# First attention layer: 64-row score matmuls of two heads at a time, work ordered by pairs of key tiles, twelve of sixteen key tiles split

## The chip, the cores and the metric

The kernel runs on the 8 cores of one Trainium2 chip; each core computes one of the 8 batch entries, with no exchange between cores. The time is device microseconds of the slowest core.

## What is computed

Per core x is 2048 rows (nodes) by 256 features, and adj a symmetric 2048 x 2048 matrix of 0 and 1. All in float32:

```
layer 0: q, k, v = x Wq^T + bq, ...   4 heads of 64 features
         s = clip(q k^T / 8, -10, 10);  s = -10 where adj == 0
         for each chunk of 256 keys:  o += softmax(s over that chunk) v
         y = layernorm(o Wo^T + bo + x) * gamma + beta;  x1 = layernorm(x + y)
layer 1: h = x1 W;  e = leaky_relu(s1_i + s2_j) - 1e9 (1 - adj)
         out = layernorm(x1 + softmax(e over all keys) h)
```

Layer 0 normalises its softmax over each chunk of 256 keys by itself, and sums the 8 chunks' results.

## The kernel before

Queries are worked in 4 blocks of 512, keys in 16 tiles of 128, two tiles to a chunk. A core goes through three stages: projections (xT, q, k, v for four blocks), the attention of layer 0 (`attend`, four query blocks), and layer 1 (`gat`). The stage that the diff rewrites is the second.

**A step** of the attention is one head and one chunk for one query block: 32 steps a block (`STEPS`), 128 in all, heads outermost. In a step:

- TensorE makes scores in PSUM `S` (L1172), two tiles by 512 queries. float32 accuracy comes from float16 value and remainder: K1 holds, for a head, the value of k in 64 rows and its remainder in the other 64, K2 the same with halves exchanged, Q value and remainder of q. So a tile's score is two matmuls of 128 rows, by K1 and by K2. K2 is filled by DMA from K1 (`swap_k` on SyncE's queue, eight transfers).
- VectorE clips `S` against `limit`, the mask made of adj, into `probs` (L793; four slots).
- ScalarE takes exp in place (L578), 1024 elements for each partition.
- For *split* tiles the value of probs is read as its upper 16 bits (bfloat16), and the remainder is made as float16 in `prest`, by VectorE (L800, first tile of chunks 0, 3, 6) or GpSimd (L430, second tile of chunks 0, 1, 3, 4, 6, 7). The product of a split tile is three 16-bit matmuls for each 128 queries (L1198 to L1200); that of a *whole* tile one float32 matmul, recorded as two (L1202). Nine tiles of sixteen are split.
- Products go to PSUM `O` (two banks), 64 columns and the sum of probs in a 65th. VectorE takes the reciprocal of the sum (L812) and scales (L827), GpSimd adds the result to `ctxs` (L424).

The products of a step are issued `LAG` = 3 steps behind its scores. Each engine's program is a fixed list in this order: every step's instructions, and at set steps the pieces of other work: projection and two layer norms of the block before (`pe_mix`, `dve_mix`, `pool_mix`), transposes of the next block's adjacency (`ADJ_STEPS`; TensorE into PSUM `C`, ScalarE into `limit`), and the mask of layer 1 (`MASK_STEPS`). Semaphores alone tie the engines; each waits in its own order. GpSimd's queue also issues the loads of adj, SyncE's all other transfers.

In the projections, `qk_value` (ScalarE, L566) reads q or k from PSUM with four operations of 64 rows by 512, and `qk_rest` (VectorE, L768) makes the remainder with four of the same size; `xT_rest` (L758) then frees the way for the next block's matmuls (L1128).

Of the kernel before, what the change touches and what calls it, by code (L numbers as in the profile page):

```python
# [29 lines left out]
P = 128  # L30
# [4 lines left out]
def adj_resnorm_kernel(nc, x, adj, Wq, bq, Wk, bk, Wv, bv, Wo, bo, gamma, beta, W1, a1, out):  # L35
# [23 lines left out]
    DVE_REST = (0, 3, 6)  # L59
    POOL_REST = (0, 1, 3, 4, 6, 7)  # L60
    SPLIT_TILES = sorted([KT * j for j in DVE_REST] + [KT * j + 1 for j in POOL_REST])
    OSB = 3
    LAG = 3
# [8 lines left out]
    with ExitStack() as ctx:  # L72
# [3 lines left out]
        def sem(name):  # L76
# [12 lines left out]
        probs = sb("probs", [P, 4, KT, BLK], F32)  # L89
        prest = sb("prest", [P, 8, BLK], F16)  # L90
        g_prest = prest[:, :, :].rearrange("p (k i) c -> p k i c", i=KT)
# [11 lines left out]

        osb = sb("osb", [P, OSB, NT, DH], F32)
        rz = sb("rz", [P, 2, NT], F32)
# [9 lines left out]

        s12 = sb("s12", [P, MT, 2], F32)
# [15 lines left out]
        k1f = K1[:, :, :].rearrange("p a b -> p (a b)").bitcast(F32)  # L132
        k2f = K2[:, :, :].rearrange("p a b -> p (a b)").bitcast(F32)
        s1row = k1f[:, 0:2 * BLK].rearrange("p (i q) -> p i q", i=2)
        gprobs = [probs[:, i, :, :] for i in range(4)]
        gprobs += [k1f[:, (2 + 2 * i) * BLK:(4 + 2 * i) * BLK].rearrange("p (i c) -> p i c", i=KT) for i in range(3)]
        gprobs += [k2f[:, 4 * BLK:6 * BLK].rearrange("p (i c) -> p i c", i=KT)]
        GP = len(gprobs)
        GR = 4
        run = k2f[:, 0:BLK]  # L140
        ones = k2f[:, BLK:BLK + P]
        onesb = k2f[:, BLK + P:BLK + P + P // 2].bitcast(BF16)
        s1diag = k2f[:, 2 * BLK:3 * BLK].rearrange("p (t c) -> p t c", t=NT)
        mdiag = k2f[:, 3 * BLK:4 * BLK].bitcast(BF16).rearrange("p (i t c) -> p i t c", i=2, t=NT)


        pbf = probs[:, :, :, :].rearrange("p s i c -> p (s i c)").bitcast(BF16).rearrange(
            "p (s i c two) -> p s i c two", s=4, i=KT, two=2)[:, :, :, :, 1]
# [19 lines left out]
        O = ctx.enter_context(nc.psum_tensor("O", [P, 2, BLK], F32))  # L168
        C = ctx.enter_context(nc.psum_tensor("C", [P, 2, BLK], F32))
        Sf = S[:, :, :, :].rearrange("p a b c -> p (a b) c")  # L170
        Cb = C[:, :, :].rearrange("p a c -> p (a c)").bitcast(BF16).rearrange("p (a c) -> p a c", a=2)
        Cn = C[:, :, :].rearrange("p a c -> p (a c)").rearrange("p (t f) -> p t f", t=NT)

# [10 lines left out]
        k_swapped, v_made, v_ones = sem("k_swapped"), sem("v_made"), sem("v_ones")  # L184
# [28 lines left out]
                      q_split, k_split, v_made, x1T_split, h_read, acc_read, v_split, pv_done, k_swapped)  # L213
# [24 lines left out]
        def g_rest(eng, k, done):  # L238

            eng.wait_ge(g_exped, k + 1)  # L240
            if k >= GR:
                wait_used(eng, k - GR)
            eng.tensor_tensor(g_prest[:, k % GR, :, :], gprobs[k % GP], g_hi(k), ALU.subtract).then_inc(done, 1)  # L243
# [8 lines left out]

        def adj_stage(n, t, m):
# [4 lines left out]
            return slot[:, m % (MT // 2) * P:(m % (MT // 2) + 1) * P]  # L258

# [8 lines left out]
        def rest_slot(s, i):  # L268

            return s % 4 + 4 * i  # L270

        def adds(t):

            return t // CH * (CH - 1) + max(t % CH - 1, 0)

        def rests(t, chunks):

            return t // CH * len(chunks) + sum(j <= t % CH for j in chunks)
# [17 lines left out]
        ADJ_STEPS = (15, 16, 17, 18, 22, 23, 24, 25)  # L296
        LIMIT_AT = [((), ()), ((), ()), ((), (0, 1)), ((2, 3), (4, 5, 6, 7))]
        MASK_STEPS = (5, 7, 8, 9, 10, 12, 13, 20)
        Y_STEPS = (17, 19, 20, 21)

        @block.sync
        def _(sp):
# [28 lines left out]
            halves = (slice(0, 64), slice(64, 128))  # L331

# [5 lines left out]
            def swap_k(n):  # L338
# [1060 lines left out]
```

## Time and profile before

| what | us |
|---|---|
| median of 3 runs (range) | 549.26 (548.69 to 553.57) |
| profiled execution, its own time | 547.32 |
| its span, slowest core | 545.5 |
| spans of the 8 cores | 540.3 to 545.5 |

| engine, whole span | busy us | share |
|---|---|---|
| TensorE matmul | 484.2 | 89% |
| VectorE | 451.6 | 83% |
| TensorE weight load | 371.2 | 68% |
| ScalarE | 362.2 | 66% |
| GpSimd | 327.9 | 60% |

Busy time is the union of an engine's instructions. A matmul's record includes its way through the array, so in a dense stream the distance between starts, not the duration, is its cost. "Idle before" is the time in which the engine had nothing running before instructions of a group, with what ended it.

### The profile page before, as it was taken

The page shows a single profiled execution, that of the slowest core. Times are in us where ns is not written, and L with a number is a line of the kernel's source. Part 1 is how long each engine was busy: PE and PEld are TensorE (multiplying, and loading weights), DVE is VectorE, ACT ScalarE, POOL GpSimd, SP SyncE. Part 2 cuts the span into 40 slices and gives each one's busy share as a digit, 9 for nine tenths or more (in the row PEclk, how much of TensorE's full clock was granted, in tenths as well). Part 3 has the DMA queues.
Part 4 walks back from the last instruction along what each step waited for, and adds up shares of the span by engine and source line. Part 5 has one row for each costly group of instructions (what it writes and reads, how often), then busy time and mean ns, then how long its engine had stood idle before and what let it go on. Part 6 is the DMA issues. An engine that isn't in the chain of part 4 may idle for free.

```text
span 545.5 us, 11939 instructions; the slowest of 8 cores (540.3 to 545.5 us)
## 1 busy us (share of the span) xinstructions
PE 484.2 (89%) x4808; PEld 371.2 (68%) x4808; DVE 451.6 (83%) x810; ACT 362.2 (66%) x449; POOL 327.9 (60%) x356
## 2 busy tenths in 40 slices
PE   4999799999999998999799999988245999999993
PEld 3556477788878876887677886776221777777773
DVE  2588899989999999999989999988888779784623
ACT  3578744885778874779576777455258686969750
POOL 0234574767887968879667879965103455545560
PEclk9999999999999999999799999999565899999998
DMA  6995991000000025004110000020000000100002
GB/s 187 136 159 120 174 154 40 2 1 2 1 3 1 3 78 78 2 2 56 24 49 32 2 1 2 1 79 1 39 0 0 2 1 1 40 0 20 22 1 77
DMA packets 19414, 21.73 MB, mean 40 GB/s; under 512 B 1440, under 2 KB 17824, under 8 KB 19360
## 3 DMA queue, kind: packets, MB, share of 16 engines
q0 software_dynamic: 7488, 8.39, 11.2%
q1 hardware_dynamic: 11872, 12.59, 8.4%
q8 instruction: 38, 0.62, 0.5%
q14 instruction: 16, 0.13, 0.1%
HBM read 23.07 MB, written 2.10 MB: 46 GB/s over the span
## 4 chain that ended last, share of the span: by engine, by line
PE 53%; DVE 26%; issue 8%; ACT 7%; DMA 4%; POOL 2%; SPq 1%; POOLq 0%; ACTq 0%; DVEq 0%
PE S L1172 10%; DVE probs L793 9%; PE O L1202 9%; PE S L1292 5%; PE S L1291 5%; PE S L1293 5%; PE S L1128 4%; DVE prest L800 3%; PE O L1269 3%; PE O L1271 3%; DVE osb L827 3%; DMA K<-K 2%; ACT Q L566 2%; ACT probs L578 2%; PE C L1128 2%
## 5 line engine op out<-in xcount | busy, mean ns | idle before, releaser
L578 ACT ACTIVATE probs<-probs,lift 128x1024 f32<-128x1024 f32 x128 | 146.6, 1147 | 92.4 <-DVE probs L793 91.3
L793 DVE SCALAR_TENSOR_TENSOR probs<-S,limit 128x1024 f32<-128x1024 f32 x128 | 155.4, 1215 | 8.2 <-PE S L1172 7.7
L430 POOL TENSOR_TENSOR prest<-probs 128x512 f16<-128x512 f32 x96 | 104.7, 1091 | 59.3 <-ACT probs L578 59.1
L1172 PE MATMUL S<-Q,K 128*128 128x512 f16 x512 | 132.1, 381 | 3.5 <-DVE probs L793 2.2
L1202 PEld LDWEIGHTS O<-V,probs 128*128 128x128 f32 x896 | 124.0, 192 | 14.8 <-POOL prest L430 4.0
L1202 PE MATMUL O<-V,probs 128*128 128x65 f32 x896 | 127.2, 276 | 1.9 <-POOL prest L430 1.1
L424 POOL TENSOR_TENSOR ctxs<-ctxs,osb 128x256 f32<-128x256 f32 x112 | 89.6, 800 | 7.7 <-DVE osb L827 5.1
L1198 PE MATMUL O<-V,probs 128*128 128x65 f16 x576 | 77.7, 194 | 6.5 <-DVE osb L827 5.3
L1199 PE MATMUL O<-V,probs 128*128 128x64 f16 x576 | 78.1, 195 | 0.0
L1200 PE MATMUL O<-V,prest 128*128 128x65 f16 x576 | 77.2, 193 | 0.0
L1198 PEld LDWEIGHTS O<-V,probs 128*128 128x128 bf16 x576 | 65.4, 117 | 14.0 <-DVE prest L800 4.4
L1293 PE MATMUL S<-V,prest 128*128 128x257 f16 x256 | 70.2, 274 | 0.0
L1172 PEld LDWEIGHTS S<-Q,K 128*128 128x128 f16 x512 | 44.7, 99 | 37.1 <-DVE probs L793 3.0
L243 POOL TENSOR_TENSOR prest<-probs 128x1024 f16<-128x1024 f32 x16 | 30.3, 1893 | 54.1 <-ACT probs L680 54.1
L1199 PEld LDWEIGHTS O<-V,probs 128*128 128x128 bf16 x576 | 54.5, 98 | 4.7
L800 DVE TENSOR_TENSOR prest<-probs 128x512 f16<-128x512 f32 x48 | 55.0, 1146 | 1.8 <-ACT probs L578 1.8
L1200 PEld LDWEIGHTS O<-V,prest 128*128 128x128 f16 x576 | 54.8, 99 | 0.0
L827 DVE TENSOR_TENSOR osb<-O,rz 128x256 f32<-128x256 f32 x112 | 47.5, 424 | 3.8
L243 POOL TENSOR_TENSOR prest<-K 128x1024 f16<-128x1024 f32 x16 | 30.3, 1893 | 26.0 <-ACT K L680 26.0
L1292 PE MATMUL S<-V,probs 128*128 128x256 f16 x128 | 35.9, 281 | 0.0
L604 ACT ACTIVATE limit<-limit,floor 128x1024 bf16<-128x1024 bf16 x32 | 35.9, 1135 | 0.0
L1291 PE MATMUL S<-V,probs 128*128 128x257 f16 x128 | 35.7, 279 | 0.0
(154 smaller groups left out, 909.7 us busy)
## 6 DMA issues: line engine op xcount, KB each, us to landing
limit<-adj POOLq DMA_DIRECT2D x12, 512.0 KB, 17.5
xin<-x SPq DMA_DIRECT2D x5, 512.0 KB, 4.5
K<-K SPq DMA_DIRECT2D x8, 256.0 KB, 6.2
Q<-x1t SPq DMA_DIRECT2D x4, 512.0 KB, 3.2
out<-x1t SPq DMA_DIRECT2D x3, 512.0 KB, 3.0
probs<-x SPq DMA_DIRECT2D x2, 512.0 KB, 12.1
Q<-adj POOLq DMA_DIRECT2D x4, 256.0 KB, 6.3
x1t<-x SPq DMA_DIRECT2D x1, 512.0 KB, 9.8
```

The costliest lines, as they stand in the source:

```text
L424: pool.tensor_tensor(dst, dst, osb[:, t % OSB, :, :], ALU.add).then_inc(summed, 1)
L430: pool.tensor_tensor(prest[:, rest_slot(s, 1), :], probs[:, s % 4, 1, :], pbf[:, s % 4, 1, :], ALU.subtract).then_inc(pool_rest_made, 1)
L578: act.activation(probs[:, s % 4, :, :], probs[:, s % 4, :, :], ACT.Exp, scale=1.0 / SC, bias=lift[:, 0:1]).then_inc(exped, 1)
L793: dve.scalar_tensor_tensor(probs[:, s % 4, :, :], S[:, s % 2, :, :], -CLIP, limit[:, j * KT:(j + 1) * KT, blk(n)], ALU.max, ALU.min).then_ ...
L800: dve.tensor_tensor(prest[:, rest_slot(s, 0), :], probs[:, s % 4, 0, :], pbf[:, s % 4, 0, :], ALU.subtract).then_inc(rest_made, 1)
L827: dve.tensor_tensor(dst, o_step(t)[0], rz[:, t % 2, :].unsqueeze(2).to_broadcast([P, NT, DH]), ALU.mult).then_inc(o_scaled, 1)
L1172: last = pe.matmul(S[:, s % 2, i, :], lhsT=K[:, h, m * P:(m + 1) * P], rhs=Q[:, n, h, :], start=r == 0, stop=r == 1)
L1198: pe.matmul(o, lhsT=hi, rhs=Vp[:, m, 0, h, :], start=i == 0, stop=False)
L1199: pe.matmul(o[:, 0:DH], lhsT=hi, rhs=Vp[:, m, 1, h, 0:DH], start=False, stop=False)
L1200: last = pe.matmul(o, lhsT=rest, rhs=Vp[:, m, 0, h, :], start=False, stop=i == KT - 1)
L1202: last = pe.matmul(o, lhsT=probs[:, s % 4, i, cols], rhs=V[:, m, h * DV:(h + 1) * DV], start=i == 0, stop=i == KT - 1)
L1293: last = pe.matmul(acc[:, 0:F + 1], lhsT=lo, rhs=Vg[:, m, 0, 0:F + 1], start=False, stop=end)
```

## The change

- **Scores.** K and Q now hold two heads on the 128 rows (64 each), value and remainder in separate arrays (`K[:, kind, o, :]`, `Q[:, n, kind*FT+o, :]`). A step is one key tile and two heads: three products (value by value, remainder by value, value by remainder) for each head, six matmuls of 64 rows and 512 columns, the two heads' alternating, each head in its own PSUM bank. K2 and the eight DMAs that filled it are gone. There are still 128 steps of 2 x 512 columns.
- **Order.** A unit is now a pair of key tiles (one chunk, two heads): both scores, then both heads' products of the pair two units behind (`LAG` = 2 pairs); reciprocal, scaling and addition are done for two heads at once, in 64 larger instructions each instead of 128. probs has six slots instead of four, the products three PSUM banks, one of which (`bank(v)` = 1) is used in every pair.
- **Split tiles.** Twelve: GpSimd makes the remainders of tiles 0, 2, 3, 4, 6, 8, 10, 11, 12, 14, VectorE those of 7 and 15, each for both heads at once (1024 elements). Whole are 1, 5, 9 and 13.
- **Other work in the attention** has one PSUM bank, `D`, after the first block, instead of two: the adjacency transposes, the transposes of `ctxs`, the projection (two tiles at a time) and the transpose of x1 (in two halves). Their places are renumbered by pairs.
- **Projections.** `qk_value` and `qk_rest` take two operations of 128 rows instead of four of 64.

```diff
-    DVE_REST = (0, 3, 6)
-    POOL_REST = (0, 1, 3, 4, 6, 7)
-    OSB = 3
-    LAG = 3
+    DVE_REST = (7, 15)
+    POOL_REST = (0, 2, 3, 4, 6, 8, 10, 11, 12, 14)
+    SPLIT_TILES = sorted(DVE_REST + POOL_REST)
+    OSB = 2
+    LAG = 2
+    SLOTS = 6
...
-        Q = sb("Q", [P, NB, H, BLK], F16)
-        K1 = sb("K1", [P, H, N], F16)
-        K2 = sb("K2", [P, H, N], F16)
+        Q = sb("Q", [P, NB, 2 * FT, BLK], F16)
+        K = sb("K", [P, 2, FT, N], F16)
...
-            def swap_k(n):
-
-                sp.wait_ge(k_split, n + 1 + AHEAD)
-                sp.wait_ge(k_swapped, n * 32 + AHEAD)
-                for i in range(2):
-                    sp.dma_start(K2[halves[i], :, blk(n)], K1[halves[1 - i], :, blk(n)]).then_inc(k_swapped, 16)
...
+            def rest(t):
+
+                if tile(t) in POOL_REST:
+                    pool.wait_ge(exped, t + 1)
+                    pool.tensor_tensor(prest[:, t % SLOTS, :, :], probs[:, t % SLOTS, :, :], pbf[:, t % SLOTS, :, :],
+                                       ALU.subtract).then_inc(pool_rest_made, 1)
...
+                for u in range(SLOT):
+                    p = n * SLOT + u
+                    if p > 0:
+                        rest(2 * p - 1)
+                    if p > LAG:
+                        accumulate(p - LAG - 1)
...
+                    rest(2 * p)
...
                 for o in range(FT):
-                    for r in range(2):
-                        rr = slice(64 * r, 64 * r + 64)
-                        dst = Q[rr, n, 2 * o + r, :] if w == 0 else K1[rr, 2 * o + r, blk(n)]
-                        last = act.activation(dst, Sf[rr, 2 * w + o, :], ACT.Identity, bias=bqk[rr, w, o:o + 1])
+                    last = act.activation(qk_part(n, w, 0, o), Sf[:, 2 * w + o, :], ACT.Identity, bias=bqk[:, w, o:o + 1])
...
+                dve.scalar_tensor_tensor(probs[:, t % SLOTS, :, :], S[:, t % 2, :, :], -CLIP,
+                                         limit[:, tile(t), blk(n)].unsqueeze(1).to_broadcast([P, 2, BLK]),
+                                         ALU.max, ALU.min).then_inc(clipped, 1)
...
                 for u in range(SLOT):
                     p = n * SLOT + u
+                    if p > LAG:
+                        recip(p - LAG - 1)
+                        scale(p - LAG - 1)
...
+                    clip(n, 2 * u)
+                    clip(n, 2 * u + 1)
+                    if p > 0:
+                        rest(2 * p - 1)
...
+                if n > 0:
+                    pe.wait_ge(lim_made, n * 2 * NT + u)
...
-                for i in range(KT):
-                    m = j * KT + i
-                    for r, K in enumerate((K1, K2)):
-                        last = pe.matmul(S[:, s % 2, i, :], lhsT=K[:, h, m * P:(m + 1) * P], rhs=Q[:, n, h, :],
-                                         start=r == 0, stop=r == 1)
+                passes = ((0, 0), (1, 0), (0, 1))
+                for kk, qk in passes:
+                    for e in range(2):
+                        rows_e = slice(e * DH, (e + 1) * DH)
+                        last = pe.matmul(S[:, t % 2, e, :], lhsT=K[rows_e, kk, o, m * P:(m + 1) * P],
+                                         rhs=Q[rows_e, n, qk * FT + o, :],
+                                         start=(kk, qk) == passes[0], stop=(kk, qk) == passes[-1])
...
+                if x == 0:
+                    pe.wait_ge(exped, made)
+                    pe.wait_ge(rest_made, rests(made - 1, DVE_REST))
+                    pe.wait_ge(pool_rest_made, rests(made - 1, POOL_REST))
+                if v > 2:
+                    pe.wait_ge(o_scaled, v // 2 - 1 + x)
...
+                for u in range(SLOT):
+                    p = n * SLOT + u
+                    score(n, 2 * u, no_wait=p == 0)
...
+                    score(n, 2 * u + 1, no_wait=p == 0)
...
+                    if p >= LAG:
+                        pv(2 * (p - LAG))
+                        pv(2 * (p - LAG) + 1)
```

## Rows read from the trace of the kernel before

**Rows 1.** Busy time by stretch (PE, PEld, DVE, ACT, POOL), granted clock, DMA.

```profile
58.60:368.20 309.60, 295.32 (x3458) 235.42 (x3456) 292.64 (x513) 212.98 (x212) 236.93 (x257) 0.99 0.18 33
```

**Rows 2.** Who waited for whom, 58.6 to 368.2 us: total, times, longest.

```profile
ACT probs L578 <- DVE probs L793: 91.3, 91, 4.4
POOL prest L430 <- ACT probs L578: 59.1, 43, 6.0
```

**Rows 3.** The same view, TensorE's waits alone.

```profile
PE O L1198 <- DVE osb L827: 5.3, 3, 3.2
...
PE O L1202 <- POOL prest L430: 1.1, 3, 0.7
...
PE S L1172 <- DMA K<-K: 0.7, 1, 0.7
```

**Rows 4.** TensorE's timeline: start, duration, line, operation.

```profile
130.49 1.90 PE L1202 MATMUL O<-V,probs 128*128 128x65 f32 x16
132.22 1.03 PE L1172 MATMUL S<-Q,K 128*128 128x512 f16 x4
133.08 0.19 PE L1198 MATMUL O<-V,probs 128*128 128x65 f16 x1
...
133.81 1.02 PE L1172 MATMUL S<-Q,K 128*128 128x512 f16 x4
134.68 0.33 PE L1202 MATMUL O<-V,probs 128*128 128x65 f32 x2
...
135.96 0.63 PE L1213 MATMUL C<-ident,ctxs 128*128 128x128 f32 x4
```

**Rows 5.** VectorE's groups, 58.6 to 368.2 us: busy us, mean ns; idle before.

```profile
L800 DVE TENSOR_TENSOR prest<-probs 128x512 f16<-128x512 f32 x48 | 55.0, 1146 | 1.8 <-ACT probs L578 1.8
L827 DVE TENSOR_TENSOR osb<-O,rz 128x256 f32<-128x256 f32 x112 | 47.5, 424 | 3.8
L812 DVE RECIPROCAL rz<-O 128x4 f32<-128x4 f32 x128 | 22.1, 173 | 2.5 <-PE O L1202 1.2 <-PE O L1200 1.2
...
L851 DVE TENSOR_TENSOR cTl<-C,cTh 128x512 f16<-128x512 f32 x6 | 4.1, 680 | 0.0
```

**Rows 6.** VectorE's timeline: two remainders.

```profile
63.37 0.68 DVE L800 TENSOR_TENSOR prest<-probs 128x512 f16<-128x512 f32 x1
...
67.91 1.58 DVE L800 TENSOR_TENSOR prest<-probs 128x512 f16<-128x512 f32 x1
```

**Rows 7.** GpSimd's groups, whole span (all L430 and L424 are in the attention).

```profile
L430 POOL TENSOR_TENSOR prest<-probs 128x512 f16<-128x512 f32 x96 | 104.7, 1091 | 59.3 <-ACT probs L578 59.1
...
L424 POOL TENSOR_TENSOR ctxs<-ctxs,osb 128x256 f32<-128x256 f32 x112 | 89.6, 800 | 7.7 <-DVE osb L827 5.1
```

**Rows 8.** GpSimd's groups, whole span: larger operations of the same kind.

```profile
L243 POOL TENSOR_TENSOR prest<-probs 128x1024 f16<-128x1024 f32 x16 | 30.3, 1893 | 54.1 <-ACT probs L680 54.1
...
L440 POOL TENSOR_TENSOR x1t<-xin,rows 128x512 f32<-128x512 f32 x8 | 11.5, 1442 | 0.0
```

**Rows 9.** Chain of waits before the attention: start, duration, what (one round's).

```profile
34.77 2.76 PE S L1128 x12
...
37.56 0.68 ACT Q L566
...
41.12 0.76 DVE Q L768
...
43.43 1.24 DVE xTl L758
...
51.20 2.12 ACT limit L555 x2
...
59.71 11.16 DMA K<-K
```

**Rows 10.** Busy time by stretch: 10 us of the projections, columns as in rows 1.

```profile
34.00:44.00 10.00, 8.83 (x56) 5.54 (x56) 8.65 (x14) 6.49 (x10) 2.01 (x4) 1.00 0.75 171
```

More of the change, by code:

```diff
@@ L266, in n_whole, with tile, sub_head, bank @@
             return [t for t in range(NT) if n * NT + t not in SPLIT_TILES]
[L268 to L278, printed above, removed]
+        def tile(t):
+            return t % MT
+        def sub_head(v):
+            return (v + v // 2) % 2
+        def bank(v):
+            return ((0, 1), (2, 1))[v // 2 % 2][v % 2]
+        def pair_banks(p):
+            return R[:, p % 2:p % 2 + 2, :]
+        def adds(p):
+            return p // CH * (CH - 1) + max(p % CH - 1, 0)
+        def rests(t, tiles):
+            return sum(tile(x) in tiles for x in range(t + 1))
         def bcast(i):
@@ L518, in _ @@
                 attend(n, False)
-            if CH - 1 in POOL_REST:
-                rest(NB - 1, STEPS - 1)
-            for s in range(LAG + 1):
-                accumulate(NB - 1, STEPS + s - LAG - 1)
+            rest(TB - 1)
+            for p in range(TB // 2 - 3, TB // 2):
+                accumulate(p)
             for s in sorted(pool_mix):
-                if s not in Y_STEPS:
+                if s not in (9, 10, 11, 12):
                     pool_mix[s](NB - 1)
@@ L713, in _ @@
             normalise(1, NB - 1, 0, x1t)
-            x1T_value(NB - 1)
+            for h in range(2):
+                x1T_value(NB - 1, h)
             read_h(NB - 1)
@@ L1079, in _ @@
                 run_max(0, m)
-            x1T_rest(NB - 1)
+            for h in range(2):
+                x1T_rest(NB - 1, h)
             for m in range(7, early):
@@ L1159, in v, with score @@
                 last.then_inc(v_psum, 1)
-            def score(n, s, head=False):
+            def score(n, s, no_wait=False):
                 t = n * STEPS + s
-                h, j = s // CH, s % CH
-                if isinstance(n, int) and h == 0 and j * KT % NT == 0:
-                    pe.wait_ge(k_swapped, (j * KT // NT + 1) * 32 + AHEAD)
-                if not head:
+                m, o = tile(t), t % STEPS // MT
+                if n == 0 and o == 0 and m % NT == 0:
+                    pe.wait_ge(k_split, m // NT + 1 + AHEAD)
+                if not no_wait:
@@ L1238, in attend @@
             def attend(n, first):
-                for s in range(STEPS):
-                    if first and s == 1:
+                adj = FIRST_ADJ if first else ADJ
+                for u in range(SLOT):
+                    p = n * SLOT + u
+                    score(n, 2 * u, no_wait=p == 0)
+                    if first and u == 0:
                         pe.wait_ge(k_split, NB + AHEAD)
-                    score(n, s, head=first and s < 2)
-                    if first and s == LAG:
+                    score(n, 2 * u + 1, no_wait=p == 0)
+                    if first and u == LAG:
@@ L1259, in shift @@
+                    if not first and u in pe_mix:
+                        pe_mix[u](n - 1)
+                    if n < NB - 1 and u in adj:
+                        transpose_adj(n + 1, adj.index(u))
+                    if u == 12:
+                        mix_T(n, 0)
             def shift(k):
@@ L1344, in _ @@
                 attend(n, False)
-            for s in range(LAG):
-                pv(NB - 1, STEPS + s - LAG)
-            mix_T(NB - 1, 0)
+            for v in range(TB - 2 * LAG, TB):
+                pv(v)
             pe.wait_ge(w1_split, 1)
@@ L1354, in _ @@
                 gat_h(n)
-            x1T(NB - 1)
+            for h in range(2):
+                x1T(NB - 1, h)
             gat_h(NB - 1)
-            pe.wait_ge(o_scaled, TB)
+            pe.wait_ge(o_scaled, TB // 2)
             run_transpose(0)
```

432 lines of the change are left out of this document (216 added, 216 removed).

## The prediction

> **What bounds the kernel now.** I read the busy time by stretch first. The first layer's attention, from 58.6 to 368.2 us, is 309.6 us of a 545.5 us span, and TensorE is busy in 295.3 and VectorE in 292.6 of it, so both are at their limit, while GpSimd has 236.9 and ScalarE 213.0 [rows 1]. The waits there say the same from the other side: ScalarE waits 91 us for VectorE's clips and GpSimd 59 us for ScalarE's exponentials, so these two only follow; TensorE's longest wait is 5.3 us [rows 2, 3]. Busiest engine over stretch is 295.3 / 309.6 = 0.954, the efficiency that I carry over. Before the attention, the chain of waits is a ring of TensorE, ScalarE and VectorE [rows 9]. The rest of the kernel (second layer) is hardly touched.
>
> **TensorE, scores.** Four 512-column matmuls take 132.22 to 133.08 = 0.86 us for a step, 0.215 each [rows 4]; there are 128 such steps. The changed step has six matmuls of 64 rows for one key tile and two heads. Six one after another cost 1.29; if the two heads' matmuls, on the upper and lower half of the rows, run together, 0.645. No row shows a 64-row matmul. I take 0.645, because a pair fills the same 128 rows by 512 columns as one matmul of [rows 4]: 128 x (0.645 - 0.86) = -27.5 us. The other end is +55. The Trainium skill ("TensorE: Matmul & The Clock Gate", Part 3) says that matmuls in different row groups run concurrently, about 4 ns apart, which would make the step 0.66 us; nothing in the trace bears it out yet.
>
> **TensorE, products.** A step with both tiles whole lasts 132.22 - 130.49 = 1.73 us, with both split 133.81 - 133.08 = 0.73, with one of each 135.96 - 134.68 = 1.28 [rows 4]. Three, three and two of eight (both split, mixed, whole) give 9.49 us per head and block now. With twelve tiles split, four mixed and four split steps give 8.04. Sixteen times -1.45 is -23.2 us.
>
> **TensorE, going to and fro.** 64-row scores and 128-row products alternate, 128 changes in all. A 65-column matmul lasts 0.19 us, while 24 of them follow each other in 0.73, one each 0.03 [rows 4], so 0.16 us is in the pipe. If a change empties it, 128 x 0.16 = 20.5 us; if not, 0; I take 20.5 as the nearest row says how long emptying is. The Trainium skill ("TensorEngine Tiling (Array Packing)", Key Properties) has that a change of tiling mode drains TensorE, which speaks against this change; by it the term is kept. TensorE: 295.3 - 27.5 - 23.2 + 20.5 = 265.1 us (244.6 without the last).
>
> **VectorE.** Clips: as many, as large; the limit is read twice by a repeated stride, same element count, so 0. Rests: 48 of 512 elements cost 55.0 us [rows 5]. There will be 2 x 2 x 4 = 16 of 1024. One of 512 took 0.68 alone and 1.58 beside a GpSimd operation [rows 6]; doubled 1.36 to 3.16, at the mean 2.3: 36.7 us, -18.3 (-33 to -4). Reciprocals: 128 become 64, with 8 elements instead of 4; at 0.18 each 22.1 becomes 11.5, -10.6. Scalings: 54.3 us (128 of 0.424) become 64 of 512 elements; the PSUM subtraction of 512 takes 0.68 [rows 5], so 43.5, -10.8. VectorE: 292.6 - 39.7 = 252.9 us.
>
> **GpSimd.** Rests: 96 of 512 elements, 104.7 us, become 10 x 2 x 4 = 80 of 1024. The same subtraction of 1024 takes 1.893 in the second layer [rows 8]: 151.4 us, +46.7; the other end is twice the 1.091 that 512 cost here [rows 7], 174.6. Additions of a product: 112 at 0.80 = 89.6 [rows 7] become 56 of 512 elements at the 1.442 of the residual addition [rows 8]: 80.8, -8.8 (twice 0.80: no gain). GpSimd: 236.9 + 37.9 = 274.8 us (to 307 with both upper ends). ScalarE's exponentials keep number and size: 213.
>
> **Waits that are added.** The adjacency transposes share one bank after the first block, so each waits for ScalarE's reading of the one before. They stand a pair of key tiles apart; one copy is hidden behind such a pair (some 4.5 us), else 16 times its 1.06 us [rows 9] come. The second product of a pair always writes the same bank, so it waits for VectorE's scaling of the pair before it; queued behind it on TensorE are the next scores, for which VectorE's clips wait. Reciprocal and scaling are 0.86 us, TensorE has 1.3 of scores and 1.0 of the first product to do ahead of it: 1.4 us to spare, gone only where a rest or a layer-norm piece stands ahead. Two pairs of delay cover GpSimd's longer rest (1.9 against 1.0). No cost apart from the 0.954.
>
> **Moved.** The layer-norm steps, output transposes (one bank, x1 in halves) and masks keep their work but for two more small operations each on ScalarE and VectorE per block, under 0.3 us. The adjacency loads are the same eight issues on GpSimd's queue, two of them earlier. On SyncE's queue the eight swaps of K go, ahead of the W1 load and the residual loads, which start earlier. The chain shows 11.16 us of swap, yet TensorE waited 0.7 for it [rows 3, 9] with VectorE busy, so I count 0.7 as nothing.
>
> **Before the attention.** One round of the ring: matmuls 2.76, four ScalarE operations of 0.68, four VectorE ones of 0.75, and 1.24 [rows 9]. Operations of 64 rows by 512 become half as many of 128 rows by 512, at the same duration each: 2.9 us shorter. But TensorE is busy 8.83 of the 10 us [rows 10], so 1.1 of it comes through, and 3.5 over three rounds (0 if transfers hold it, 8.7 if TensorE's work moved aside).
>
> **Sum.** All three engines fall below 295; GpSimd is now the longest: 274.8 / 0.954 = 288.1 us, -21.5. With -3.5 that is -25.0. The profiled execution took 547.3 (span 545.5), so 522.3; the median of the runs shown is 1.9 above the profiled one, so 524, and for the pieces costed at nothing I say **525 us**.
>
> **Rivals.** (a) *The two heads' matmuls run one after another.* Place: the scores; price 1.29 us a step. TensorE is then 295.3 + 55.0 - 23.2 = 327.1, stretch 342.9, **579 us**, slower. For it: no row shows them together. Against: only the geometry. It decides from a step of 1.04 us, where TensorE (without emptying) is back at 295. (b) *They overlap in part*: a step stays at 0.86 and the pipe empties: TensorE 292.6, stretch 306.7, **543 us**. (c) *GpSimd becomes a worse bound*: 307 us of work, since it and VectorE hinder each other [rows 6], stretch 322, **558 us**. The Trainium skill ("SBUF — State Buffer", on the shared port pair) has it that a VectorE operation with two SBUF inputs and a GpSimd operation exclude each other for a whole instruction; the 1.58 beside the 0.68 agrees. Against it: VectorE does such rests 16 instead of 48 times. (d) *The stretch packs better*, with fewer instructions on VectorE: GpSimd works without a pause, stretch 275, so 547.3 - 34.6 - 3.5 + 1.9 = **511 us**; against it, TensorE and VectorE are within 10% of GpSimd, and all three wait for each other in order.
>
> **Chances.** The forecast 0.54 (its own range 513 to 537), (a) 0.12, (b) 0.12, (c) 0.10, (d) 0.12. Range 507 to 555: all of the forecast and (b), most of (d), half of (c). One per cent is 5.5 us, about what a measurement can tell from no change: faster (below 543.8) 0.54 + 0.12 + half of (b) = 0.72; within 0.06 + 0.04 of (c) = 0.10; slower 0.18.
>
> **What would show it.** Scores: six-matmul groups that last 0.65 us, starts of the two heads' matmuls a few ns apart; 1.29 is (a), 0.86 (b). Products 0.73 and 1.28 as now; the first product after scores late by up to 0.16. GpSimd's rests 1.9 us, its busy time near 275 of 288, and TensorE waiting for GpSimd's rests, which it now does for 1.1 us [rows 3]. VectorE near 253. The first score at about 55 instead of 58.7 us. Wrong would be: a low granted TensorE clock in the attention, or TensorE waiting long for scalings.

## The result, and the profile after

The changed kernel takes **553.88 us** (median; 549.61 to 569.37), against 549.07 us for the kernel before on the same chips: ratio **1.0068 [1.0047, 1.009]**. It is 0.7% slower where 4.4% faster was forecast. The medians cover all runs of either kernel, the ratio leaves out those in which one die was disturbed. The profiled execution took 552.79 us, with a span of 550.9 on core 4 (540.8 to 550.9 over the cores).

Busy time by stretch, first score to last product, columns as in [rows 1] (stretch, its length, then TensorE, its weight loads, VectorE, ScalarE, GpSimd, granted clock, DMA). First core 4, the slowest:

```profile
55.00:373.30 318.30, 282.93 (x3902) 207.09 (x3901) 275.03 (x354) 214.36 (x216) 273.44 (x185) 0.91 0.16 31
265.00:275.00 10.00, 5.13 (x70) 3.72 (x66) 9.93 (x13) 1.40 (x3) 7.08 (x7) 0.83 0.00 0
275.00:285.00 10.00, 8.79 (x66) 6.95 (x68) 5.75 (x9) 6.82 (x10) 6.86 (x4) 0.62 0.32 107
```

and core 2, one of the fastest:

```profile
51.10:361.40 310.30, 271.59 (x3901) 197.45 (x3901) 273.74 (x354) 213.96 (x216) 273.68 (x185) 0.94 0.16 30
```

The first score comes 3.6 us earlier, the tail behind the attention is as long as it was (177.6 us), so the loss is all in this stretch: 310 to 318 us on the eight cores, against 309.6 in [rows 1] (307 to 310 on the others of its cores). Every engine's busy time is below 283 us, and none of them fills the stretch: the busiest covers 282.9 / 318.3 = 0.89 of it, not 0.954. The granted clock is 0.91 to 0.94 here, where it was 0.99, so part of TensorE's 283 us is work at the lower of its two levels (1.2 GHz, not 2.4). The rest of the stretch is time in which TensorE stands: 318.3 - 282.9 = 35.4 us on core 4 and 38.7 on core 2, against 309.6 - 295.3 = 14.3 before and 288.1 - 265.1 = 23.0 in the forecast. Both parts are larger than forecast.

The groups of the same stretch (busy us, mean ns, idle before them):

```profile
L447 POOL TENSOR_TENSOR prest<-probs 128x1024 f16<-128x1024 f32 x80 | 156.5, 1964 | 28.9 <-ACT probs L596 28.8
L1240 PE MATMUL R<-V,probs 128*128 128x65 f16 x768 | 107.6, 201 | 23.2 <-DVE osb L846 14.1 <-issue 8.8 <-POOL prest L447 0.2
L1212 PE MATMUL S<-Q,K 64*128 64x512 f16 x768 | 103.1, 402 | 5.8 <-DVE probs L816 5.7
L824 DVE TENSOR_TENSOR prest<-probs 128x1024 f16<-128x1024 f32 x16 | 36.4, 2273 | 1.2 <-ACT probs L596 1.2
L831 DVE RECIPROCAL rz<-R 128x8 f32<-128x8 f32 x63 | 12.5, 198 | 22.2 <-PE R L1244 19.7 <-PE R L1242 2.5
L846 DVE TENSOR_TENSOR osb<-R,rz 128x512 f32<-128x512 f32 x55 | 38.0, 691 | 1.9
L866 DVE SCALAR_TENSOR_TENSOR nmr<-mv,rs 128x4 f32<-128x4 f32 x6 | 9.7, 1614 | 3.2 <-POOL rs L432 3.2
```

Who waited for whom there (total, times, longest):

```profile
PE R L1240 <- DVE osb L846: 14.1, 5, 4.7
PE R L1240 <- issue: 8.8, 3, 4.2
PE R L1159 <- DVE cTl L871: 6.3, 2, 3.8
PE R L1240 <- POOL prest L447: 0.2, 1, 0.2
```

TensorE hardly waits for GpSimd (0.2 us). It waits in a few long pieces for VectorE: 14.1 us for the scaling against 6.1 before (5.3 of it before L1198, [rows 3]), another 6.3 until VectorE has read the transposes of `ctxs` out of the one bank that the adjacency transposes need too, and 8.8 that the view can't name. VectorE's remainders are behind the 8.8 (shortest, median, longest ns, where in the span):

```profile
L824 DVE TENSOR_TENSOR prest<-probs x16: 1214/1862/6751, 76.4 to 364.9; 128x1024 f16<-128x1024 f32 x16
```

Sixteen equal instructions take from 1.2 to 6.75 us, and two of 6.7 to 6.9 us are on every core; the next longest is 2.4. Here is one of them, with GpSimd and TensorE around it, from the timeline (start, duration, line, operation, idle before); TensorE's products ahead of the scores left out:

```profile
221.91 1.91 POOL L447 TENSOR_TENSOR prest<-probs 128x1024 f16<-128x1024 f32 x1
...
223.09 6.70 DVE L824 TENSOR_TENSOR prest<-probs 128x1024 f16<-128x1024 f32 x1
...
223.77 1.27 POOL L441 TENSOR_TENSOR ctxs<-ctxs,osb 128x512 f32<-128x512 f32 x1
...
224.19 1.47 PE L1212 MATMUL S<-Q,K 64*128 64x512 f16 x12
...
225.00 1.26 POOL L462 TENSOR_TENSOR xin<-xin,rows 128x512 f32<-128x512 f32 x1
226.20 0.57 POOL L421 DMA_DIRECT2D WTl<-adj  x1
226.79 1.90 POOL L447 TENSOR_TENSOR prest<-probs 128x1024 f16<-128x1024 f32 x1
...
229.89 0.21 PE L1240 MATMUL R<-V,probs 128*128 128x65 f16 x1 [4.23 <-issue]
...
231.31 1.27 POOL L441 TENSOR_TENSOR ctxs<-ctxs,osb 128x512 f32<-128x512 f32 x1 [2.61 <-DVE osb L846]
```

GpSimd runs five instructions back to back from 221.91 to 228.69. VectorE's remainder, under way since 223.09, ends at 229.79: GpSimd's end plus 1.1 us, just under what it takes alone. TensorE finishes its scores at 225.66 and starts the next product 0.10 us after that end; the program has it wait there for this remainder (`rest_made`). All three waits that the view calls "issue", 8.8 us, end 0.10 us behind a VectorE remainder, on every core. The products then follow each other every 0.055 us instead of 0.03. At 265 to 275 us the same happens again (the second row of the stretch view: VectorE 9.93 of 10 us busy, TensorE 5.13), and the granted clock of the next 10 us is 0.62.

Not every remainder is kept out for so long. This one, on the same core, got in between two GpSimd instructions that follow each other without a pause, and the second of them took 2.27 us instead of its usual 1.27:

```profile
344.44 1.91 POOL L447 TENSOR_TENSOR prest<-probs 128x1024 f16<-128x1024 f32 x1
...
345.35 2.08 DVE L824 TENSOR_TENSOR prest<-probs 128x1024 f16<-128x1024 f32 x1
...
346.29 2.27 POOL L441 TENSOR_TENSOR ctxs<-ctxs,osb 128x512 f32<-128x512 f32 x1
```

The forecast's kernel steps themselves are in the timeline. Scores of two steps, then the mixed products of both heads:

```profile
150.58 1.47 PE L1212 MATMUL S<-Q,K 64*128 64x512 f16 x12
...
151.98 0.20 PE L1240 MATMUL R<-V,probs 128*128 128x65 f16 x1
...
154.72 0.38 PE L1167 MATMUL R<-WTh,cTh 128*128 128x256 f16 x2
```

Twelve score matmuls take 151.98 - 150.58 = 1.40 us, 0.70 a step where the kernel before has 0.86 [rows 4]; the two heads' matmuls start 3 to 4 ns apart, a pair every 0.216 us. The mixed products take 2.74 for two heads, 1.37 each.

### The profile page after: what moved, and what is told of

Same layout as the page of the kernel before. It is cut to its first block, busy times and chain, and to the rows that moved or that the text cites. A ratio compares the mean times of both kernels' runs of the same rounds, so it can differ in the third digit from the quotient of the medians.

```text
span 550.9 us, 12442 instructions; the slowest of 8 cores (540.8 to 550.9 us)
## 1 busy us (share of the span) xinstructions
PE 470.6 (85%) x5241; PEld 343.6 (62%) x5256; DVE 420.5 (76%) x638; ACT 351.1 (64%) x437; POOL 367.9 (67%) x293
## 4 chain that ended last, share of the span: by engine, by line
PE 51%; POOL 17%; DVE 15%; issue 11%; ACT 2%; DMA 2%; SPq 1%; POOLq 0%; ACTq 0%; DVEq 0%
POOL prest L447 7%; PE S L1212 7%; POOL ctxs L441 6%; PE R L1244 6%; PE S L1167 5%; PE S L1348 5%; PE S L1347 5%; PE S L1349 5%; DVE probs L816 4%; PE R L1327 3%; PE R L1325 2%; PE R L1167 2%; PE R L1240 2%; PE R L1242 2%; PE R L1241 2%
## 5 line engine op out<-in xcount | busy, mean ns | idle before, releaser
L447 POOL TENSOR_TENSOR prest<-probs 128x1024 f16<-128x1024 f32 x80 | 156.5, 1964 | 28.9 <-ACT probs L596 28.8
L1240 PE MATMUL R<-V,probs 128*128 128x65 f16 x768 | 107.6, 201 | 23.2 <-DVE osb L846 14.1
L1240 PEld LDWEIGHTS R<-V,probs 128*128 128x128 bf16 x768 | 89.5, 120 | 53.7 <-issue 32.0
L1212 PE MATMUL S<-Q,K 64*128 64x512 f16 x768 | 103.1, 402 | 5.8 <-DVE probs L816 5.7
L1241 PE MATMUL R<-V,probs 128*128 128x64 f16 x768 | 107.1, 201 | 0.0
L1242 PE MATMUL R<-V,prest 128*128 128x65 f16 x768 | 105.9, 198 | 0.0
L1244 PE MATMUL R<-V,probs 128*128 128x65 f32 x512 | 99.8, 308 | 0.0
L241 POOL TENSOR_TENSOR prest<-probs 128x1024 f16<-128x1024 f32 x24 | 45.4, 1893 | 64.4 <-ACT probs L707 64.4
L441 POOL TENSOR_TENSOR ctxs<-ctxs,osb 128x512 f32<-128x512 f32 x56 | 75.0, 1340 | 18.9 <-DVE osb L846 18.8
L1244 PEld LDWEIGHTS R<-V,probs 128*128 128x128 f32 x512 | 84.6, 208 | 0.0
L1242 PEld LDWEIGHTS R<-V,prest 128*128 128x128 f16 x768 | 76.4, 103 | 0.0
L1241 PEld LDWEIGHTS R<-V,probs 128*128 128x128 bf16 x768 | 76.3, 103 | 0.0
L846 DVE TENSOR_TENSOR osb<-R,rz 128x512 f32<-128x512 f32 x56 | 38.7, 691 | 1.9
```

Of the source, the lines that this page charges most:

```text
L441: pool.tensor_tensor(dst, dst, osb[:, p % OSB, :, :], ALU.add).then_inc(summed, 1)
L447: pool.tensor_tensor(prest[:, t % SLOTS, :, :], probs[:, t % SLOTS, :, :], pbf[:, t % SLOTS, :, :], ALU.subtract).then_inc(pool_rest_made, 1)
L1212: last = pe.matmul(S[:, t % 2, e, :], lhsT=K[rows_e, kk, o, m * P:(m + 1) * P], rhs=Q[rows_e, n, qk * FT + o, :], start=(kk, qk) == passes ...
L1240: pe.matmul(o, lhsT=hi, rhs=Vp[:, m, 0, h, :], start=i == 0, stop=False)
L1241: pe.matmul(o[:, 0:DH], lhsT=hi, rhs=Vp[:, m, 1, h, 0:DH], start=False, stop=False)
L1242: last = pe.matmul(o, lhsT=rest, rhs=Vp[:, m, 0, h, :], start=False, stop=i == KT - 1)
```

## The experiments

The first theory, S in the expectations, was that VectorE's remainders, which read two SBUF operands, are **kept out** while GpSimd's operations follow each other, and that TensorE stands behind them and falls to the lower clock. Its rivals: G, GpSimd is the limit by its own amount alone; T, TensorE's own work is; S2 (experiment 2), the remainders' own length hurts. Behind the first four runs came P, which makes a number of S: GpSimd's time and VectorE's two-input operations add up to one sum, whichever engine has them, and that sum sets the stretch. F and Q are about how long VectorE is kept out (F: by one GpSimd instruction at a time; Q: until GpSimd pauses), C is that the clock is a cost of its own. The stretches below are those of the eight cores. Ratios are to the kernel before.

**1. No remainder on VectorE.** Ten tiles split, all of them on GpSimd.

```diff
-    DVE_REST = (7, 15)
+    DVE_REST = ()
...
-                    pe.wait_ge(rest_made, rests(made - 1, DVE_REST))
```

> The changed kernel with tiles 7 and 15 whole: VectorE makes no remainders, ten tiles are split, GpSimd's list is untouched, TensorE has 17.6 us more (32 steps of 1.28 instead of 0.73 us). Theory S (VectorE's operations with two SBUF inputs are kept out as long as GpSimd's operations follow each other without a pause, up to 6.7 us, and TensorE stands behind them and falls to the lower clock): the 4 to 5 us stalls of TensorE vanish, granted clock in the attention above 0.95, total 538 to 546. Theory G (GpSimd has too much work, whatever VectorE does): no change, 550 to 555. Theory T (TensorE's own work sets the time, at the clock it gets): 8 to 17 us slower, 560 to 570.

537.88 us, ratio 0.9814 [0.9766, 0.9861], 2.5% under the changed kernel. Stretch by core, core 0:

```profile
52.70:351.10 298.40, 284.23 (x3772) 214.01 (x3771) 240.79 (x338) 214.84 (x216) 261.45 (x183) 0.97 0.17 32
```

TensorE's sum grows by 17.6 us of work (sixteen tiles, two heads, 1.28 - 0.73 = 0.55 each at the steps of [rows 4]), yet the stretch is 296 to 302 us and the clock 0.97. GpSimd's sum falls from 273.4 to 261.5 although it has the same instructions. TensorE waits 5.1 us for the scaling:

```profile
PE R L1239 <- DVE osb L846: 5.1, 3, 3.4
```

Sixteen instructions on VectorE cost more than they save on TensorE: it stands 13 to 15 us instead of 35 to 39. S's mechanism holds, though its 538 to 546 is missed by 0.1 us; G's 550 to 555 and T's 560 to 570 are out.

**2. The remainders on VectorE nearly empty.** 8 of 512 columns, so most of the remainder is left out; the split stays, so TensorE's work is that of the changed kernel.

```diff
-  dve.tensor_tensor(prest[:, t % SLOTS, :, :], probs[:, t % SLOTS, :, :], pbf[:, t % SLOTS, :, :],
+  dve.tensor_tensor(prest[:, t % SLOTS, :, 0:8], probs[:, t % SLOTS, :, 0:8], pbf[:, t % SLOTS, :, 0:8],
```

> The changed kernel with VectorE's sixteen remainders cut to 8 of 512 queries (the rest of the remainder is left at zero or stale): the same sixteen operations with two SBUF inputs at the same places, 1.1 us shorter each. Theory S, entry kept out: some of them still last 4 to 5.5 us, most of the stalls stay, 545 to 551. Rival S2 (it is their own length that hurts, 36 us of VectorE): all last under 1 us, 535 to 543. Theory G: 550 to 555.

541.36 us, 0.9861 [0.9829, 0.9894]; stretch 299 to 308. The remainders' durations:

```profile
L825 DVE TENSOR_TENSOR prest<-probs x16: 163/575/6137, 76.1 to 355.3; 128x16 f16<-128x16 f32 x16
```

An instruction with 0.16 us of work takes 6.14 us, and the sixteen together 21 to 22 us instead of 2.6. It is the waiting, not the arithmetic, so S2's durations (all under 1 us) are out; the total lies in S2's 535 to 543 all the same and below the 545 to 551 of S, so S had the mechanism and too high a price. With 17.6 us less work for TensorE than experiment 1 it is not faster than that.

**3. The two tiles' remainders on GpSimd.** All twelve there.

```diff
-    DVE_REST = (7, 15)
-    POOL_REST = (0, 2, 3, 4, 6, 8, 10, 11, 12, 14)
+    DVE_REST = ()
+    POOL_REST = (0, 2, 3, 4, 6, 7, 8, 10, 11, 12, 14, 15)
```

> The changed kernel with the remainders of tiles 7 and 15 on GpSimd: twelve there, none on VectorE; GpSimd has 16 x 1.89 = 30 us more, TensorE the same. Theory G: GpSimd is the bound, the attention grows by 25 to 30, total 575 to 583. Theory S: the stalls go (-10), but GpSimd at 303 us becomes the bound, 560 to 572. If TensorE's work alone mattered: 540 to 550.

552.38 us, 1.0049 [1.0022, 1.0076]: the time of the changed kernel. None of the three expectations is met: G's 575 to 583 is far off, S's 560 to 572 is too high, TensorE alone at 540 to 550 too low. Core 0:

```profile
51.60:362.50 310.90, 271.49 (x3902) 197.41 (x3901) 240.98 (x338) 214.49 (x216) 291.73 (x201) 0.95 0.16 30
```

The work only changed its engine: GpSimd 291.7 us, VectorE 241 instead of 275, stretch 311 to 314. VectorE's 275 us, 22 above the forecast, were therefore not what cost the time, and GpSimd's 273 us alone can't have been the limit either, as 18 more cost nothing. But the same time has another make-up. No remainder is kept out any more; what VectorE now waits for are GpSimd's results in the layer norm, which come late in GpSimd's longer list, and VectorE's clips and scalings are queued behind them:

```profile
DVE nmr L866 <- POOL rs L432: 16.2, 4, 5.2
DVE st L853 <- POOL r L323: 7.8, 4, 3.5
```

That is 24.0 us, against 5.0 in the changed kernel and 5.1 in experiment 1. GpSimd is also busy in 0.94 of this stretch, near full by itself. So the equal time alone doesn't show that the work counts the same on either engine.

**4. GpSimd with less to do.** Its additions of the products touch 2 of 128 columns; most of the sum over the chunks is left out.

```diff
-  pool.tensor_tensor(dst, dst, osb[:, p % OSB, :, :], ALU.add).then_inc(summed, 1)
+  pool.tensor_tensor(dst[:, :, 0:2], dst[:, :, 0:2], osb[:, p % OSB, :, 0:2], ALU.add).then_inc(summed, 1)
```

> The changed kernel with GpSimd's addition of the products cut to 2 of 128 columns (most of the sum over chunks is left out): GpSimd loses 55 to 65 us of work and has pauses; all waits and orders stay. Theory G: the attention becomes TensorE's, 280 to 288 us, total 513 to 522. Theory S: the same direction, since GpSimd's pauses let VectorE in: remainders below 3.2 us, no TensorE stall above 2 us. Theory T (TensorE's own work): at most 5 us faster, 546 or more.

531.21 us, 0.9652 [0.9594, 0.971]; stretch 286 to 294, GpSimd 216. The VectorE remainders are untouched in code, and now:

```profile
L824 DVE TENSOR_TENSOR prest<-probs x16: 1212/1216/2051, 75.5 to 340.0; 128x1024 f16<-128x1024 f32 x16
```

The median is the instruction's own 1.22 us and the longest 2.05. The waits under "issue" are gone. S has its remainders below 3.2 us; but a TensorE wait of 4.7 us stays where it expected none above 2, and the total is not the 513 to 522 that G expected. With GpSimd far from full, TensorE still stands 23 to 24 us, 10.4 of it for the scaling and 6.0 for the shared bank (core 4): with no remainder above 2.1 us, long hold-outs can't be behind these waits.

**5. Scores in another order.** Three matmuls of one head, then three of the other.

```diff
-                for kk, qk in passes:
-                    for e in range(2):
+                for e in range(2):
+                    for kk, qk in passes:
```

> The changed kernel with the six matmuls of a step in another order: three of the first head, then three of the second, nothing else. If neighbouring matmuls on different halves of the rows run at the same time and the order is kept: twelve matmuls of a pair last 2.3 to 2.6 instead of 1.40 us, TensorE has 58 to 75 us more and becomes the bound, total 590 to 620. If the overlap does not depend on the order: 1.40 us and 552 to 555. Theory G or P (GpSimd and the port are the bound): the first 20 us of it are hidden, so 585 to 605.

553.92 us, 1.0121 [1.007, 1.0171]. Timeline, the scores and the first product behind them:

```profile
149.84 1.48 PE L1212 MATMUL S<-Q,K 64*128 64x512 f16 x12
...
151.24 0.20 PE L1240 MATMUL R<-V,probs 128*128 128x65 f16 x1
```

A pair still takes 1.40 us, and the two halves' matmuls still start about 10 ns apart. The time is the 552 to 555 expected for an overlap that doesn't depend on the order. So this run doesn't take the overlap away and says nothing of its price. Whether the machine code keeps the order of the source stays open.

**6. GpSimd's remainders in halves.** Two instructions of 512 elements instead of one of 1024.

```diff
+  for e in range(2):
+      last = pool.tensor_tensor(prest[:, t % SLOTS, e, :], probs[:, t % SLOTS, e, :], pbf[:, t % SLOTS, e, :],
+                                ALU.subtract)
+  last.then_inc(pool_rest_made, 1)
```

> The changed kernel with each of GpSimd's eighty remainders made in two instructions of 512 elements, VectorE's sixteen left whole. Theory F (a held-out VectorE operation gets in after the GpSimd instruction that is running): no VectorE remainder above 1.2 + 1.3 us, the 6.7 us ones gone, total 543 to 550. Theory Q (it gets in only when GpSimd's queue has a pause): the longest stay above 5 us, total 552 to 560, since GpSimd has some 4 us more.

562.45 us, 1.0263 [1.0225, 1.0301]; stretch 318 to 331, GpSimd 281 to 285.

```profile
L826 DVE TENSOR_TENSOR prest<-probs x16: 1211/1310/7601, 73.5 to 374.2; 128x1024 f16<-128x1024 f32 x16
```

Shorter instructions ahead of it don't let VectorE in sooner: the longest remainder grows from 6.9 to 7.6 us, and the sixteen take 45 to 53 us instead of 36. F falls. Q's rule is too simple as well: the remainder at 345.35 us above got in without a pause. What decides whether VectorE gets in behind one GpSimd instruction or behind several isn't known. The time is 2.5 us above Q's 552 to 560.

**7. Eleven split.** Tile 15 whole, tile 7 on GpSimd.

```diff
+    DVE_REST = ()
+    POOL_REST = (0, 2, 3, 4, 6, 7, 8, 10, 11, 12, 14)
```

> The changed kernel with tile 15 whole and the remainder of tile 7 on GpSimd: eleven split tiles, none on VectorE. Against the run with ten: TensorE 8.8 us less, GpSimd 15 us more (about 276 each). Theory P (what counts is GpSimd's time plus VectorE's two-input operations, 292 us of it give a stretch of 311): 276 gives 293 to 297, total 533 to 537. If TensorE alone counts: stretch 288 to 290, 527 to 530. If GpSimd's queue without pauses hurts through the small layer-norm operations of VectorE: 538 to 545.

548.87 us, 0.9999 [0.996, 1.0038]. Core 0:

```profile
54.60:358.10 303.50, 279.60 (x3834) 206.15 (x3833) 241.42 (x338) 214.54 (x216) 276.02 (x191) 0.95 0.14 27
```

A miss of P's 533 to 537: with 276 us on GpSimd and nothing on VectorE the stretch is still 304 to 314. The 538 to 545 for small layer-norm operations is missed too. The trace shows what P left out: VectorE's waits for GpSimd, and one of them in the timeline with the TensorE wait behind it.

```profile
DVE st L853 <- POOL r L323: 8.8, 4, 3.5
DVE nmr L866 <- POOL rs L432: 7.9, 4, 3.0
```

```profile
183.28 0.75 DVE L853 BATCH_NORM_STATS2 st<-r 128x6 f32<-128x256 f32 x2 [2.69 <-POOL r L323]
...
187.43 0.80 PE L1159 MATMUL R<-identb,limit 128*128 128x128 bf16 x6 [4.40 <-DVE cTl L871]
```

VectorE waits 16.7 us for GpSimd's layer-norm results (5.1 in experiment 1), and TensorE's two longest waits, 4.4 and 4.9 us, stand behind two of these. This is read from the trace; no run takes these waits away.

**8. A steady start for TensorE.** Experiment 1 and 14 extra matmuls, with results that nobody reads, in the first three pairs, and one wait for the adjacency moved ahead.

```diff
+            def filler(count):
+                for _ in range(count):
+                    pe.matmul(D, lhsT=xTh[:, 0, 0:P], rhs=xTh[:, 0, 0:BLK], start=True, stop=True)
...
+                    if first and u in (1, 2):
+                        filler((0, 2, 1)[u])
                     score(n, 2 * u + 1, no_wait=p == 0)
+                    if first and u == 0:
+                        pe.wait_ge(lim_made, 2 * NT)
+                    if first and u in (0, 1):
+                        filler((3, 8)[u])
```

> The kernel with ten split tiles (VectorE makes no remainders) plus 14 matmuls of 512 columns into an idle PSUM bank in the first three pairs, where TensorE otherwise stands still for 0.3 to 1.7 us at a time; they add work and change no other result. Theory C (these pauses bring the clock down to 1.2 GHz and it stays there for some 10 us of products): granted clock 1.00 from 55 to 75 us, first products 0.41 instead of 0.67 us a pair of records, 4 to 6 us faster than 537.9, 532 to 534. Rival: VectorE or GpSimd bound that stretch, 536.5 to 540.

536.75 us, 0.9801 [0.9765, 0.9838]; stretch 296 to 298, clock 0.98 to 0.99. The slow beginning is gone from the clock (1.00 from 55 to 75 us on core 0, against 0.91 in experiment 1), the time moves by 1.1 us, within the interval of experiment 1. C's 4 to 6 us don't show.

**9. Less for VectorE beside GpSimd.** Experiment 1, and the layer norm's product of mean and reciprocal deviation made by GpSimd.

```diff
+  pool.tensor_scalar(nmn[:, :], mv[:, :, 0], -1.0, None, ALU.mult).then_inc(nm_made, 1)
...
+  pool.tensor_tensor(nmr[:, :], nmn[:, :], rs[:, 1, :], ALU.mult).then_inc(ln_shift[kind], 1)
```

> The kernel with ten split tiles, and in the attention the six products mean times rstd (128 x 4 elements, two SBUF inputs) made by GpSimd right behind its own rstd instead of by VectorE. Theory Q (VectorE's small operation is held out behind GpSimd's queue, up to 1.86 us, with the clips behind it): 2 to 5 us faster than 537.9, 533 to 536. Rival: TensorE sets the time and these waits are covered: 537 to 540.

536.35 us, 0.979 [0.974, 0.9841]; stretch 294.6 to 299.4. It lies between the two expectations and isn't told apart from experiment 1.

**10. Nine split.** One GpSimd remainder fewer than in experiment 1.

```diff
-    POOL_REST = (0, 2, 3, 4, 6, 8, 10, 11, 12, 14)
+    POOL_REST = (0, 2, 3, 4, 6, 8, 10, 12, 14)
```

> Nine split tiles (GpSimd 0, 2, 3, 4, 6, 8, 10, 12, 14), none on VectorE: against ten, TensorE 8.8 us more (293), GpSimd 15 us less (246). Theory T (with ten tiles TensorE is the bound at a share of 0.954): stretch 307, total 545 to 549. Theory P (GpSimd's time and the port still set it): 528 to 534. If both matter: 537 to 543.

540.29 us, 0.9841 [0.9797, 0.9885]. Core 0:

```profile
50.50:348.20 297.70, 289.63 (x3707) 222.45 (x3706) 237.98 (x338) 215.47 (x216) 247.02 (x175) 0.99 0.16 30
```

TensorE is the limit again, with 0.973 of the stretch and the clock at 0.99 on this core; it stands 8 us. P expected 528 to 534 and T 545 to 549; the 537 to 543 for both together is met. Nine and ten can't be told apart.

**11. Experiments 8 and 9 together.** On top of experiment 1, the two edits as they stand above.

> Ten split tiles, the mean-times-rstd products on GpSimd and the 14 filler matmuls at the start of the attention together. If their gains add (2 to 5 and about 1): 531 to 535; if TensorE's own work is the bound: 536 to 538.

Ratio 0.9787 [0.9722, 0.9851] (the median of all its runs is 546.68 us); stretch 294 to 295. No more than experiment 1 within what can be told.

**12. Both heads on one half of the rows.** Experiment 1, with the second head's scores read from the first head's rows; the second head of each pair is left out.

```diff
-                        rows_e = slice(e * DH, (e + 1) * DH)
+                        rows_e = slice(0, DH)
```

> Ten split tiles; the second head's scores are made from the first head's rows (the second head of each pair is left out), so that all six 64-row matmuls of a step fall on the same half of the rows; number, shape and order are the same. If two 64-row matmuls overlap only on different halves: twelve matmuls last 2.6 instead of 1.40 us, TensorE 284 + 76 = 360, stretch 360 to 377, total 598 to 616. If a 64-row matmul is simply faster: 1.40 us and 536 to 540.

623.76 us against 547.44, above the 598 to 616 expected; the stretch is the 360 to 377 expected on cores 0 to 4 (362 to 370, granted clock 0.97 to 0.99) and longer on cores 5 to 7 (387 to 389, at 0.92 to 0.93). The scores in core 0's timeline, and the first product behind them:

```profile
147.71 2.76 PE L1212 MATMUL S<-Q,K 64*128 64x512 f16 x12
...
150.40 0.21 PE L1239 MATMUL R<-V,probs 128*128 128x65 f16 x1
```

The same twelve matmuls take 150.40 - 147.71 = 2.69 us, 1.9 times the 1.40. So the overlap comes from the two halves, and it is worth some 69 us of the stretch (cores 0 to 4, against experiment 1). This would have been rival (a).

## Why the prediction was wrong

**The step that failed is the Sum**: "GpSimd is now the longest: 274.8 / 0.954 = 288.1", with "No cost apart from the 0.954" for the waits. The 0.954 was the share that TensorE had of the stretch before. To carry it over to GpSimd puts at nothing what GpSimd's and VectorE's operations on SBUF do to each other, and what is queued behind them. What the runs showed in its place: GpSimd's 273.4 us fill 0.86 to 0.88 of the stretch, and TensorE, forecast to work 265.1 us and to stand 23.0, works 271.5 to 282.9 and stands 35 to 39 (310 to 318 us, 22 to 30 above the forecast).

| kernel | GpSimd + VectorE remainders | TensorE busy | TensorE stands | stretch, us |
|---|---|---|---|---|
| 4, additions cut | 216 + 19 = 236 | 262–271 | 23–24 | 286–294 |
| 10, nine split | 247 | 289–295 | 8 | 297–303 |
| 1, ten split | 261 | 282–288 | 13–15 | 296–302 |
| 2, nearly empty | 262 + 3 = 265 | 269–279 | 29–30 | 299–308 |
| before | 237 + 33 = 270 | 293–296 | 14–15 | 307–310 |
| 7, eleven split | 276 | 279–290 | 23–27 | 304–314 |
| 3, twelve on GpSimd | 292 | 271–275 | 38–40 | 311–314 |
| the change | 273 + 19 = 293 | 272–283 | 35–39 | 310–318 |
| 6, halves | 283 + 19 = 302 | 277–290 | 39–46 | 318–331 |

The second column is GpSimd's busy time and VectorE's remainders at the 1.21 us that each takes alone (19 for sixteen).

- **Shown by runs:** VectorE's remainders beside a full GpSimd queue cost more than they save. Taken away, they give back 16 us (experiment 1); emptied of their work, 12.5, with single instructions of 0.16 us of work still lasting 6.1 (2); with room made beside them, 22.7, and no remainder above 2.1 (4).
- **Argued, not shown:** that the two engines' times add up to one sum (P). Over 0.954 the change's sum gives 307 and the halves' 317, near what they have. But experiment 2 would have 278 and has 299 to 308, experiment 7 would have 289 and has 304 to 314, and P's forecasts for 7 and 10 both missed. Also the sum counts some time twice: GpSimd's 273.4 hold 12 us by which the same instructions are longer than in experiment 1 (261.5), as they would be if they waited for VectorE there.
- **A second wait, read from the traces:** with more on GpSimd, its layer-norm results come late, and VectorE stands 24.0 us for them in experiment 3 and 16.7 in 7.
- **The clock, read and not isolated:** experiment 4 has the same matmuls as the changed kernel at a granted clock of 0.95 to 0.98 instead of 0.91 to 0.94. On average over the cores its stretch is 24 us shorter: 14 us less standing, and 10 us less busy time for the same work. Between cores of the changed kernel it is the same: 310 us at 0.94, 318.3 at 0.91, where TensorE stands no longer (35.4 us).

The Trainium skill ("SBUF — State Buffer", on the shared port pair) says that the two engines take the pair by an exclusive lock, whichever starts first has it for its whole instruction, and the other is blocked entirely. The runs agree on the exclusion, in both directions (VectorE's remainder of 6.70 us, GpSimd's addition of 2.27). They differ in the length: VectorE can be kept out through several GpSimd instructions in a row, 6.1 to 7.6 us, against 1.9 for the longest of them.

The signs that the prediction named as wrong, a low granted clock in the attention and TensorE waiting long for scalings, both came. The measured time lies near the slow end of the stated range of 507 to 555 us; a slower kernel had a chance of 0.18.

Step by step:

- **Scores**: right. 0.70 against 0.645, which leaves 1.40 - 1.29 = 0.11 us per pair of steps for the change of tile shape and all else. Experiment 12 shows what carries it.
- **Going to and fro**: mis-sized, on the safe side: 64 x 0.11 = 7 us instead of 20.5. The Trainium skill ("TensorEngine Tiling (Array Packing)", Key Properties) has TensorE drain at such a change; the 0.11 us is the most that this costs here; that a drain is what it consists of was not tried.
- **Products**: the split ones right (0.73); a mixed one 1.37 instead of 1.28, 5.8 us over 64.
- **TensorE's sum**: 265.1 forecast, 271.5 to 283 measured by core. At the measured prices of the steps it would be 295.3 - 20.5 (scores, 128 x 0.16) - 17.4 (products) = 257.4, and experiment 4, at a clock of 0.98, has 261.8 on its best core; most of the rest goes with the lower clock.
- **GpSimd**: right to 0.5%: 273.4 against 274.8 (a remainder 1.96 against 1.89, an addition 1.34 against 1.44). In part that is luck: without VectorE's remainders beside it the same list takes 261.5 us (experiment 1), a remainder 1.90 and an addition 1.27, so the addition was forecast too long by about what the waiting added.
- **VectorE**: the remainders' 36.7 met by 36.4, and for the wrong reason: the mean of 2.3 is not twice a typical one but many of 1.2 to 1.9 and two of nearly 7. The sum, 275 against 253, missed 6.7 us of the tiny nmr products, which also read two SBUF operands (mean 1614 ns for four elements per row, 507 before), and subtracted the full records of instructions whose records overlap (31.6 us of overlap before, 19.5 after). Experiment 3 has that sum at 241 and the same time, so this miss didn't matter.
- **What bounds the kernel now**: the 5.3 us called TensorE's longest wait are the total of three waits, the longest 3.2 [rows 3]; nothing in the sum rests on it.
- **Waits that are added**: "1.4 us to spare" for the scaling, "gone only where a rest or a layer-norm piece stands ahead". The rule was right and the cost of nothing was wrong: the four longest of these waits, 2.5 to 4.7 us, stand behind remainders of 1.9 to 2.4 us, layer-norm pieces and the additions that prepare W1, and TensorE waited 14.1 us against 6.1. The two remainders of nearly 7 us cost 7.8 more directly, under "issue".
- **Before the attention**: 3.5 forecast, 3.6 measured on the slowest core of each. The first score lies at 50.6 to 58.0 us on the eight cores (55.4 to 58.8 before), so the agreement to 0.1 us is luck.
- **The rivals**: (c) had the mechanism with the Trainium skill's rule beside it, and took the wrong quantity: it priced GpSimd's own time at 307 us. That time was 273; the exclusion shows more in VectorE's records and in the stretch. Its chance of 0.10 rested on VectorE doing "such rests 16 instead of 48 times"; the count is a third, the elements two thirds, and GpSimd's queue has fewer pauses: its share of the stretch went from 0.77 to 0.86 or more.

**Best version.** Experiment 1 beats both: 0.9814 of before. Experiments 8, 9 and 11 lie at 0.979 to 0.980 and aren't told apart from it.

**Left open.** What decides how long VectorE is kept out. How much of the loss in experiments 3 and 7 is VectorE's wait for GpSimd's layer-norm results, which were read and not taken away. How much the lower clock costs by itself: experiment 8 suggests at most about 1 us for the start, and the later dips come with the hold-outs in every run.

## What to carry to other kernels

Before work goes from TensorE to GpSimd and VectorE, add up what GpSimd and VectorE's instructions with two SBUF operands do together. The sum is a warning and not a forecast: here it ordered the kernels roughly and missed two of them by more than 10 us. Look also at what VectorE waits for in GpSimd's list, since a fuller list delivers later. A small VectorE instruction beside a GpSimd queue without pauses isn't small: look at the longest of its group, not the mean, and at what is queued behind it. When a third engine is nearly full, a smaller gain on TensorE (ten split tiles, not twelve) can be the faster kernel.

## What the runs showed of the hardware

- Beside back-to-back GpSimd instructions a VectorE subtraction with 0.16 us of work lasted 6.14 us, and one of 1.21 us up to 6.90; with GpSimd's remainders in halves the longest of the latter was 7.60 us, with its additions cut short 2.06. The exclusion goes both ways: a GpSimd addition of 1.27 us took 2.27 beside a VectorE remainder.
- Matmuls of 64 rows by 512 columns on the two halves of the rows run as pairs, 0.216 us for two, started 3 to 4 ns apart; on one half they take 0.22 each. With three of one head ahead of three of the other in the source, the pair of steps still took 1.40 us. The Trainium skill ("TensorE: Matmul & The Clock Gate", Part 3) gives about 4 ns between starts, and the trace agrees.
- Granted clock: 0.99 in the attention before, 0.91 to 0.94 after, with 0.62 (mostly the 1.2 GHz level) in 10 us behind 10 us in which TensorE was busy for 5.13.
